# Attention A: the routing gate's logits computed once a batch, with the gate stationary in 32 columns

### Which function is being tuned?

```python
x = x + _L0_attn_a_ref(_layernorm(x), ...)
# experts, on h = _layernorm(x), shape (8, 1024, 256)
logits = jnp.einsum('bsd,ed->bse', h, gate_w)                    # gate_w: (16, 256)
scores = jax.nn.softmax(logits, axis=-1).transpose(0, 2, 1)
topk_w, topk_idx = jax.lax.top_k(scores, cap)                    # cap = 128
```

### Which lines change?

The gate is padded to 32 columns, the upper 16 of them zero. The turned tokens of the whole batch are kept in SBUF. After the eighth tile the gate is the stationary operand, 32 columns wide, and the tokens move past it in four groups of 256, whose results go to four ranges of 32 PSUM partitions. ScalarE copies the result, TensorE turns it back with two transposes, and VectorE copies the eight tiles' logits at once. The tiles are turned in steps 1 to 6 (two in steps 2 and 3) and the product stands in step 7. The turning back stands between the two halves of the next batch's transposes. The order of ScalarE's exponential for the routing and its first copy of the next batch is exchanged.

```diff
         self.stats2 = sb("stats2", [P, T, 6])
         self.mv2 = sb("mv2", [P, T, 2])
         self.rstd2 = sb("rstd2", [P, T])
-        self.xn2t = sb("xn2t", [P, KD, P])
+        self.xn2t = sb("xn2t", [P, KD, P if one_norm else S])
         self.logits = sb("logits", [P, T, E])
         self.shifted = sb("shifted", [P, T, E])
         self.expd = sb("expd", [P, T, E])
...
 
         self.out = psum_bank[:, 0:D]
         self.turn = psum_bank[:, D:2 * D].rearrange("p (k t) -> p k t", k=KD)
-        self.lg = psum_bank[:, D:D + E]
+        self.by_token = psum_bank[:, D:2 * D]
+        self.by_gate = self.sb("by_gate", [P, D])
         self.out_full = self.sem("out_full")
         self.turn_full = self.sem("turn_full")
...
     def pe_route_turn(self, pe, r, t):
         pe.wait_ge(self.xn2_ready, T * r + t + 1)
         if t > 0:
-            pe.wait_ge(self.logits_taken, T * r + t)
+            pe.wait_ge(self.turned, T * r + t)
         for k in range(KD):
             ins = pe.transpose(self.turn[:, k, :], self.xn2[:, t, k * P:(k + 1) * P], self.ident[:, :])
         ins.then_inc(self.turn_full, 1)
 
     def act_route_turn(self, act, r, t):
         act.wait_ge(self.turn_full, T * r + t + 1)
-        act.activation(self.xn2t[:, :, :], self.turn, ACT.Copy).then_inc(self.turned, 1)
-
-    def pe_route_logits(self, pe, r, t):
-        pe.wait_ge(self.turned, T * r + t + 1)
+        act.activation(self.xn2t[:, :, t * P:(t + 1) * P], self.turn, ACT.Copy).then_inc(self.turned, 1)
+
+    def pe_route_logits(self, pe, r):
+
+        pe.wait_ge(self.turned, T * (r + 1))
         for k in range(KD):
-            ins = pe.matmul(self.lg, self.xn2t[:, k, :], self.gate[:, k, :], start=(k == 0), stop=(k == KD - 1))
+            for n in range(P // EW):
+                ins = pe.matmul(self.by_token[n * EW:(n + 1) * EW, :], self.gate[:, k, :],
+                                self.xn2t[:, k, n * D:(n + 1) * D], start=(k == 0), stop=(k == KD - 1))
         ins.then_inc(self.logits_full, 1)
 
-    def dve_route_logits(self, dve, r, t):
-        dve.wait_ge(self.logits_full, T * r + t + 1)
-        dve.tensor_copy(self.logits[:, t, :], self.lg).then_inc(self.logits_taken, 1)

...
 
         def routed(s):
 
-            return {0: (), 1: (0,), 2: (1,), 3: (2, 3)}.get(s, (s,))
+            return {1: (0,), 2: (1, 2), 3: (3, 4), 4: (5,), 5: (6,), 6: (7,)}.get(s, ())
 
         t_keys = []
...
                         prob_turned(i, s - 1)
                     if before and routed(s):
                         f.act_route_turn(act, i - 1, routed(s)[0])
+                    if before and s == T - 1:
+                        f.act_route_logits(act, i - 1)
                     exps(i, s)
                     if s >= 3:
                         y_turned(i, s - 3)
                     if before and len(routed(s)) > 1:
                         f.act_route_turn(act, i - 1, routed(s)[1])
+                if ahead:
+                    f.act_turn(act, ring_s, i + 1, 0)
                 if before:
                     f.act_softmax(act, i - 1)
-                for h in range(HALVES):
-                    if ahead:
-                        f.act_turn(act, ring_s, i + 1, h)
+                if ahead:
+                    f.act_turn(act, ring_s, i + 1, 1)
...
                     scores_of(i, s)
                 if 0 <= s - 1 < T:
                     turn_prob(i, s - 1)
-                if route is not None:
+                if route is not None and s > 0:
                     if s > 4:
                         pe.wait_ge(f.out_added, T * i + s - 4)
-                    f.pe_route_turn(pe, route, routed(s)[0])
+                    if s < T - 1:
+                        f.pe_route_turn(pe, route, routed(s)[0])
+                    else:
+                        f.pe_route_logits(pe, route)
                 if 0 <= s - 2 < T:
                     values(i, s - 2)
-                if route is not None:
-                    f.pe_route_logits(pe, route, routed(s)[0])
                 if 0 <= s - 3 < T:
                     turn_y(i, s - 3)
                 if 0 <= s - 4 < T:
                     if route is not None:
-                        pe.wait_ge(f.logits_taken, T * route + s + 1)
+                        if s < T - 1:
+                            pe.wait_ge(f.turned, T * route + routed(s)[-1] + 1)
+                        else:
+                            pe.wait_ge(f.logits_taken, 2 * route + 1)
                     output(i, s - 4)
                 if route is not None:
                     for t in routed(s)[1:]:
                         f.pe_route_turn(pe, route, t)
-                        f.pe_route_logits(pe, route, t)
...
-                    step(i, s, i - 1 if before and routed(s) else None)
+                    step(i, s, i - 1 if before else None)
                 if ahead:
-                    for h in range(HALVES):
-                        f.pe_turn(pe, ring_s, i + 1, h)
+                    f.pe_turn(pe, ring_s, i + 1, 0)
+                if before:
+                    pe.wait_ge(f.out_added, T * i + T - 4)
+                    f.pe_route_back(pe, i - 1)
+                if ahead:
+                    f.pe_turn(pe, ring_s, i + 1, 1)
+                if before:
+                    pe.wait_ge(f.logits_taken, 2 * i)
...
                 for s in range(T):
                     peaks(i, s)
-                    step(i, s, i - 1 if before and routed(s) else None)
+                    step(i, s)
...
-                    dve.wait_ge(f.logits_taken, T * i)
+                    f.dve_route_logits(dve, i - 1)
+                    dve.wait_ge(f.logits_taken, 2 * i)
                     f.dve_softmax(dve, i - 1)
                 if ahead:
...
                 sp.dma_start(ident[:, :], identity).then_inc(const_loaded, 16)
-                sp.dma_start(gate[:, :, :], gate_t.rearrange("(k p) e -> p k e", p=P)).then_inc(const_loaded, 16)
-                sp.wait_ge(const_loaded, 32)
+                sp.dma_start(gate[:, :, 0:E], gate_t.rearrange("(k p) e -> p k e", p=P)).then_inc(const_loaded, 16)
+                sp.wait_ge(const_loaded, 48)
+
+            @block.gpsimd
+            def _(pool):
+                pool.memset(gate[:, :, E:EW], 0.0).then_inc(const_loaded, 16)
         with ExitStack() as causal_ctx:
             mask = causal_ctx.enter_context(nc.sbuf_tensor("mask", [P, 2, P], BF16))
             with nc.Block() as block:
```

More of the change, by code:

```diff
@@ L26 @@
 E, F = 16, 512
+EW = 32
 CAP = S * 2 // E
@@ L386, in act_route_turn, with act_route_logits, pe_route_back, dve_route_logits @@
         act.wait_ge(self.turn_full, T * r + t + 1)
-        act.activation(self.xn2t[:, :, :], self.turn, ACT.Copy).then_inc(self.turned, 1)
-    def pe_route_logits(self, pe, r, t):
-        pe.wait_ge(self.turned, T * r + t + 1)
+        act.activation(self.xn2t[:, :, t * P:(t + 1) * P], self.turn, ACT.Copy).then_inc(self.turned, 1)
+    def pe_route_logits(self, pe, r):
+        pe.wait_ge(self.turned, T * (r + 1))
         for k in range(KD):
-            ins = pe.matmul(self.lg, self.xn2t[:, k, :], self.gate[:, k, :], start=(k == 0), stop=(k == KD - 1))
+            for n in range(P // EW):
+                ins = pe.matmul(self.by_token[n * EW:(n + 1) * EW, :], self.gate[:, k, :],
+                                self.xn2t[:, k, n * D:(n + 1) * D], start=(k == 0), stop=(k == KD - 1))
         ins.then_inc(self.logits_full, 1)
-    def dve_route_logits(self, dve, r, t):
-        dve.wait_ge(self.logits_full, T * r + t + 1)
-        dve.tensor_copy(self.logits[:, t, :], self.lg).then_inc(self.logits_taken, 1)
-    def last_route(self, banks, room, sems, before=0):
+    def act_route_logits(self, act, r):
+        act.wait_ge(self.logits_full, 2 * r + 1)
+        act.activation(self.by_gate[:, :], self.by_token, ACT.Copy).then_inc(self.logits_taken, 1)
+    def pe_route_back(self, pe, r):
+        pe.wait_ge(self.logits_taken, 2 * r + 1)
+        for c in range(KD):
+            ins = pe.transpose(self.turn[:, c, :], self.by_gate[:, c * P:(c + 1) * P], self.ident[:, :])
+        ins.then_inc(self.logits_full, 1)
+    def dve_route_logits(self, dve, r):
+        dve.wait_ge(self.logits_full, 2 * r + 2)
+        dve.tensor_copy(self.logits[:, :, :].rearrange("p (n c) e -> p c n e", c=KD),
+                        self.turn.rearrange("p c (n e) -> p c n e", e=EW)[:, :, :, 0:E]).then_inc(self.logits_taken, 1)
+    def last_route(self, banks, room, sems, turns=0, logits=0):
         self.last_banks = banks
@@ L405, in last_route @@
         self.last_full, self.last_copied, self.last_logits_full, self.last_logits_taken = sems
-        self.last_before = before
+        self.last_turns, self.last_logits = turns, logits
     def pe_last_route(self, pe):
@@ L418, in pe_last_route @@
         for h in range(HALVES):
-            pe.wait_ge(self.last_copied, self.last_before + h + 1)
+            pe.wait_ge(self.last_copied, self.last_turns + h + 1)
             for t in range(TH):
```

(22 more changed lines are left out.)

### What does the profiler show before the change?

How to read it: one execution, slowest core, us unless ns; L and a number is a source line. 1 busy time by engine, 2 the same in 40 slices (tenths; PEclk the granted TensorE clock), 3 DMA queues, 4 the chain that set the end, 5 groups by cost and what they waited for, 6 DMA issues and landing times. The chain is left out here.

```text
span 3397.3 us, 53162 instructions
## 1 busy us (share of the span) xinstructions
PE 3143.2 (93%) x18004; PEld 2518.7 (74%) x18004; DVE 2122.1 (62%) x3748; ACT 1373.4 (40%) x2525; POOL 1133.8 (33%) x1049
## 2 busy tenths in 40 slices
PE   6999979999999998598998988989879999999997
PEld 6887768888888887456555565555558888888886
DVE  5666647745455554668787687876857745555553
ACT  2333333334433442345364453544633333443342
POOL 2111100015777775202203123021110005777775
PEclk9999989999999999799999999999989999999999
DMA  2111032233545443324143242431432233445453
GB/s 75 62 48 51 25 118 77 91 118 75 109 95 117 97 99 63 91 77 124 62 125 92 79 130 62 129 103 59 124 118 85 88 116 86 97 95 116 97 115 47
DMA packets 246936, 309.01 MB, mean 91 GB/s; under 512 B 21056, under 2 KB 204864, under 8 KB 246848
## 3 DMA queue, kind: packets, MB, share of 16 engines
q1 hardware_dynamic: 197696, 240.72, 22.2%
q0 software_dynamic: 49152, 67.14, 11.9%
HBM read 173.57 MB, written 117.44 MB: 86 GB/s over the span
## 5 line engine op out<-in xcount | busy, mean ns | idle before, releaser
L1109 ACT ACTIVATE f_act_out<-f_bank_g 128x512 f32<-128x512 f32 x384 | 229.5, 598 | 909.0 <-PE f_bank_g L93 908.8
L1257 DVE TENSOR_TENSOR f_h<-f_bank_u,f_act_out 128x512 f32<-128x512 f32 x384 | 265.4, 691 | 382.7 <-ACT f_act_out L1109 176.2
L93 PE MATMUL f_bank_o<-f_w_high,f_h_high 128*128 128x256 f32 x1536 | 431.0, 281 | 5.9 <-DVE f_h_low L1262 5.9
L93 PE MATMUL f_bank_o<-f_w_low,f_h_high 128*128 128x256 f32 x1536 | 430.3, 280 | 0.0
L93 PE MATMUL f_bank_o<-f_w_high,f_h_low 128*128 128x256 f32 x1536 | 430.3, 280 | 0.0
L93 PE MATMUL f_bank_g<-f_xt_high,f_w_high 128*128 128x512 f32 x768 | 311.9, 406 | 14.1 <-DVE f_w_low L971 10.3
L1994 DVE TENSOR_REDUCE b_row_shift<-b_bank_s 128x1 f32<-128x1024 f32 x256 | 310.6, 1213 | 21.7 <-PE b_bank_s L1813 20.8
L1703 ACT ACTIVATE b_prob<-b_bank_s,b_row_shift 128x1024 f32<-128x1024 f32 x256 | 284.9, 1113 | 75.7 <-DVE b_row_shift L1994 75.2
L93 PE MATMUL f_bank_g<-f_xt_low,f_w_high 128*128 128x512 f32 x768 | 300.6, 391 | 0.0
L93 PE MATMUL f_bank_g<-f_xt_high,f_w_low 128*128 128x512 f32 x768 | 300.6, 391 | 0.0
L93 PE MATMUL f_bank_u<-f_xt_high,f_w_low 128*128 128x512 f32 x768 | 300.0, 391 | 0.0
(11 more groups left out here) (226 smaller groups left out, 6777.1 us busy)
## 6 DMA issues: line engine op xcount, KB each, us to landing
prob_blocks<-b_blocks_t SPq DMA_DIRECT2D x64, 512.0 KB, 2.7
b_prob_t<-prob_blocks SPq DMA_DIRECT2D x192, 128.0 KB, 2.9
f_tok<-xn SPq DMA_DIRECT2D x32, 512.0 KB, 4.4
f_res<-x SPq DMA_DIRECT2D x32, 512.0 KB, 3.9
f_raw<-in_L_ffn_Wg SPq DMA_DIRECT2D x32, 512.0 KB, 4.1
f_raw<-in_L_ffn_Wu SPq DMA_DIRECT2D x32, 512.0 KB, 5.7
f_raw<-in_L_ffn_Wd SPq DMA_DIRECT2D x32, 512.0 KB, 7.3
a_x<-in_x SPq DMA_DIRECT2D x8, 1024.0 KB, 5.5
```

Of the source, the lines that this page charges most:

```text
L93: ins = pe.matmul(out, a(k), b(k), start=(first and n == 0), stop=(last and n == total - 1))
L1109: act.activation(act_out[:, f % 2, :], g_bank[f % 2][:, :], ACT.Gelu).then_inc(gelu_done[f % 2], 1)
L1257: dve.tensor_tensor(h[:, f % 2, :], u_bank[f % 2][:, :], act_out[:, f % 2, :], ALU.mult)\
```

### What were the times without the change?

| | before |
|---|---|
| profiled execution | 3399.31 us |
| its span in the profile | 3397.3 us |
| TensorE (PE) busy | 3143.2 us, 93% |
| VectorE (DVE) busy | 2122.1 us, 62% |
| ScalarE (ACT) busy | 1373.4 us, 40% |
| mean granted TensorE clock | 0.976 of full speed |
| 200 to 300 us (attention A): PE, DVE, ACT busy | 93.84, 64.86, 37.73 us |

### What happened to the run time?

Faster: a run takes 0.99% less time than it did.

The changed kernel takes 3366.45 us, the median of 4 runs (3365.28 to 3367.72), against 3400.32 us for the kernel before in 4 runs; the ratio is 0.9901 with a 95% interval of 0.9886 to 0.9917. The profiled spans are 3365.4 and 3397.3 us, 31.9 us apart.

What follows compares the result with a forecast made beforehand. TensorE was taken to set the pace in a batch's later steps, ScalarE and VectorE in steps 1 to 3. The 3.6 us a batch on paper was taken as 2.4, 17 us over seven batches: 3382 us, range 3369 to 3396.

Steps and rivals of the forecast that it cites:

- The gate leaves 2.9 us of TensorE's queue a batch, and the output product's wait 1.4 us: Attention A: eight tiles' gate instructions at 0.36 us each leave TensorE, and the output product's load stops waiting for logits.
- The sum: Attention A, per batch: 2.9 + 0.9 + 1.4 - 1.3 - 0.25 = 3.6 us gained on paper.
- Column groups run beside each other, sixteen instructions in 0.9 to 1.6 us: Deferred gate product: four column groups overlap as two do in attention B, taking 0.9 to 1.6 us with switches.
- The turning back adds 0.25 us and its waits are hidden: Turning the gate result back adds about 0.25 us; its waits fall behind transposes that have to be done anyhow.
- Of the gain in steps 1 to 3 part turns into other waits, so that 3.6 us become 2.4: Steps 1 to 3 hold four of eight tiles; ScalarE's exponentials and VectorE's peaks limit there, leaving 2.4 us a batch.
- The share of those steps on paper: Steps 1 to 3: four tiles' gate work at 0.36 us each, plus TensorE's 0.9 us a batch standing still before gates.
- the discount of 1.2 us: Cut from 3.6 us on paper to 2.4 us a batch, for steps 1 to 3 and their other waits.
- still wait for their turned copy: Steps 2 and 3: the doubled tiles were expected to keep waiting for their turned copy; no separate size given.
- The strongest way to the other side: Groups run serially, 3.6 us a batch; batch end stalls about 1.5 us; early steps give nothing: about 3408 us, slower chance 0.07.

### Why was the prediction right in its direction and wrong in its size?

The forecast was 17 us less, 2.4 us a batch over seven batches; 33.9 us were measured, outside the range.

The main cause of the gain is that the router's round trip left the steps. Before, every token tile went from TensorE to ScalarE, back to TensorE for its gate product, and to VectorE, and the next tile and the output product waited for it. A batch at full clock went from 56.3 to 52.1 us, 4.2 us, which is 29.4 us for seven. With the gate products deferred to step 7 but otherwise made as before, with 16 columns moving, such a batch took 54.0 us. So 2.3 of the 4.2 us came although TensorE spent more on the gate, 3.5 us in one block against 8 x 0.36 = 2.9 us. How dear these waits are was also seen when they alone were put back into the changed kernel, without gate work in the steps: it took 3413.4 us, 47.0 more than the changed kernel, with one more doubled step than the kernel before.

The other 1.9 of the 4.2 us are the four column groups, which cut the deferred product to 1.01 us. With the same wide instructions on the whole array a full-clock batch took 54.0 us as well, and the kernel 3382.4 us: 16.7 of the 33.9 us were left. What made the gain larger still is the clock. In the traces, stretches at 1.2 instead of 2.4 GHz go with 8.9 us over six batches of the kernel before, and the changed kernel's batches take 51.9 to 52.2 us with or without such a stretch. That the change itself keeps the clock up is not shown.

Point by point:

- *The gate leaves 2.9 us of TensorE's queue a batch, and the output product's wait 1.4 us.* The sum held in the later steps: the stretch from step 4 to step 7 went from 15.7 to 13.6 us, 2.1 us, which is three times 0.36 us of gate products and 0.35 us of wait (6.9 us in 20 waits). The two are one thing, though. With the waits back and no gate work the output product started 0.89 us after the turning of y, as long as the gate products and that turning took together before, since both waited for a small copy that VectorE made behind its scaling of y. So the work had been hidden in that wait.
- *Column groups run beside each other, sixteen instructions in 0.9 to 1.6 us.* Right: 1.01 us. On the whole array, one after another, the same instructions took 3.46 us and the kernel 3382.4 us. The page "TensorE: Matmul & The Clock Gate" of the Trainium skill, section "Part 3: Packing small matmuls — row/col tiling", gives 2.38 times for three column tiles of 512 moving columns; the traces here have 3.46 / 1.01 = 3.4 times for four column tiles of 256, so the direction agrees.
- *The turning back adds 0.25 us and its waits are hidden.* Right: 0.22 us, and the stretch from step 7 to the next batch grew by 0.7 us, product and turning back included. With 1.3 us taken for the product, 0.25 us for the turning back and 0.71 us for the eighth tile's gate work and wait that are gone from there, 0.8 us would follow.
- *Of the gain in steps 1 to 3 part turns into other waits, so that 3.6 us become 2.4.* This step failed. The share of those steps on paper was 4 x 0.36 + 0.9 = 2.3 us, and the discount of 1.2 us cut it to about half. Measured were 2.8 us (10.8 to 8.0), more than the undiscounted share, and 4.2 us a batch in place of 2.4. I took ScalarE and VectorE for the limit of these steps before the change. They were not: from the start of a batch to the mask product of step 4 (the one that closes a step's scores) VectorE was 10.05 us busy of 12.50 and ScalarE 5.17, and both stood in the router's chain themselves. In step 3 the second tile alone kept TensorE 2.11 us from the turning of y to the next scores, now 0.35 us. VectorE became the limit only after the change, at 9.44 us busy of 9.60. The doubled tiles "still wait for their turned copy" was wrong too: the scores follow the turning after 0.13 us, as that copy now stands in nobody's way.
- *The clock was missing from the sum.* This step failed too. The granted clock of attention A before, 0.92 to 1.00 by batches, can be read from the trace, and I priced nothing for it. It stands for about 9 us over six batches. With these and the 7 x 1.8 us that the discount took away, the 17 us become 38.5 us. Two things stood ahead of half clock in the runs. One is idle time: with the waits back, a batch in which TensorE was 1.96 us busy of the 3.70 before the clock fell had a granted clock of 0.89 and took 61.0 us. The other is the narrow gate product: with the gate deferred but 16 columns moving, TensorE was busy without a gap for 9.9 us, the last 3.3 of them the product, and then ran 6.8 us at a clock of 0.52. The clock fell near the end of this product or right behind it in five of six batches. With 256 columns moving for the same time it went on at 1.00, in all six, and the kernel took 3382.4 instead of 3392.3 us. The Trainium skill, page "TensorE: Matmul & The Clock Gate", section "HAM oscillation — how this bites in real kernels", puts the loss of the clock down to idle time of TensorE. The kernel with the waits back agrees as far as its clock fell behind a stretch with idle time (1.96 us busy of 3.70). The narrow product lost the clock without any idle time (6.60 us busy of 6.60, then 3.30 of 3.30), and there the measurement decides.
- *The strongest way to the other side, groups one after another and a stall at the end of a batch.* Neither came. The product took 1.01 us, and the stretch from step 7 to the next batch grew by 0.7 us only. With the sixteen instructions on the whole array, one after another, the kernel was still 16.7 us faster than the 3399.2 us of the kernel before in the same runs, as steps 1 to 3 took 7.9 us there against 10.8 before, where this case had them give nothing. Its own terms, 3.6 + 1.5 us more against 4 x 0.36 + 1.4 us less a batch, also add up to about 3415 us and not to the 3408 us that it named.

In the seven batches the loop gained 34.3 us (six batches, 346.7 to 312.4) and 4.2 us (the seventh, to its last output product), 38.5 us; the rest of the program returned part of it. The start of the loop came 1.5 us later, and the lead shrank from 36.6 us at the first expert product to 31.9 us at the end of the profiled executions. I followed neither.

Why the short half-clock stretches sit in the early steps of some batches and not of others, in the same program, stays open. In the kernel before, two batches began alike: TensorE was 5.08 us busy of the first 8.20 in the one (from 311.1 us) and 5.07 in the other (from 371.7 us). The first then ran 10 us at half clock, and the second kept the full clock throughout.

### What carries over to other kernels?

A side chain that hops between three engines can cost the main engine its latency at every place where the main work shares a buffer with it, even if its own work is small: collect its inputs and run it once. Price a removed hop by the distance between the main engine's starts on either side of it. Before you discount it for another engine's limit, read how long that engine really stood idle in those steps (here VectorE had 2.4 us to spare in 12.5). If collecting makes a block of products with few moving columns, turn the operands round so that many columns move, and use the free column groups: here the block form alone kept 7.5 us of the gain, the wide form 16.7, and wide with four groups 33.9.

### What was unexpected of the hardware?

- With a block of 32 gate instructions with 16 moving columns, and TensorE busy without a gap before it, the clock fell shortly before the block's end: 6.8 us from 0.75 us before that end on had a granted clock of 0.52, and the twelve products behind the block took 5.26 instead of 2.67 us. This came in five of six batches, in two of them for about half as long; 16 instructions with 256 moving columns over 3.46 us were followed by a clock of 1.00.
- A short stretch at half clock in the early steps of a batch costs almost nothing where TensorE waits for VectorE anyhow: the changed kernel's batches take 52.0 and 52.2 us with one and 51.9 to 52.1 us without. In the kernel before, stretches of 3 to 7 us there went with 0.3 to 1.5 us. Behind the narrow product, in the later steps, a stretch twice as long cost 3.3 us (54.0 against 57.3 us).
- Four column groups with float32 operands sped the product up 3.4 times, with the switches into and out of the groups included.
